# Norms of squares: the small term as a constant column beside the squares, and one norm's term added by VectorE

**Trace summary.** One profiled execution on the slowest core, in us unless ns is written; L12 is line 12 of the kernel. 1 busy time (PEld: TensorE's weight loads), 2 busy tenths in 40 slices (PEclk: granted clock), 3 DMA queues, 4 the chain that ended last, 5 costly groups with the idle time before them and its releaser, 6 DMA issues. The chain is left out here.

```text
span 3314.3 us, 65247 instructions
## 1 busy us (share of the span) xinstructions
PE 2648.8 (80%) x13412; PEld 1820.1 (55%) x13412; DVE 2424.9 (73%) x9721; ACT 1616.8 (49%) x3588; POOL 2501.0 (75%) x3006
## 2 busy tenths in 40 slices
PE   4999999999977777777775777677765999999996
PEld 2666666666654444444445666555543666565563
DVE  6999999999976666666666999766665666666664
ACT  3788888888863333333332332234443444444443
POOL 7888888888867777777766777578885577677674
PEclk9999999999995555555557999899997999999998
DMA  4433334344335455555545777555554233333331
GB/s 104 144 143 141 138 136 142 143 143 143 140 111 151 146 148 153 147 156 153 150 129 158 198 196 198 154 144 153 153 147 113 75 85 82 85 91 86 87 93 36
DMA packets 426227, 438.92 MB, mean 132 GB/s; under 512 B 124619, under 2 KB 282304, under 8 KB 426175
## 3 DMA queue, kind: packets, MB, share of 16 engines
q1 hardware_dynamic: 379325, 354.03, 34.4%
q0 software_dynamic: 43968, 83.05, 10.0%
q10 hardware_dynamic: 2882, 1.28, 0.2%
HBM read 237.28 MB, written 208.53 MB: 135 GB/s over the span
## 5 line engine op out<-in xcount | busy, mean ns | idle before, releaser
L754 POOL TENSOR_TENSOR rstd<-vv,neg_half 128x4 f32<-128x4 f32 x539 | 562.6, 1044 | 45.0
L795 POOL DMA_INDIRECT bA<-x_table,idx x392 | 380.5, 971 | 136.1 <-issue 108.5
L1735 DVE SCALAR_TENSOR_TENSOR sums<-mask,sums,ps 128x128 f32<-128x128 bf16 x980 | 309.5, 345 | 160.1 <-PE ps L1207 144.5
L947 ACT ACTIVATE square<-ps 128x512 f32<-128x512 f32 x294 | 177.5, 604 | 412.5 <-PE ps L1234 291.9
L1233 PE MATMUL ps<-w_center,sums 128*128 128x128 f32 x392 | 154.4, 497 | 190.5 <-DVE sums L1735 190.5
L826 POOL DMA_INDIRECT out<-bF,scat x196 | 196.8, 1004 | 142.6 <-ACT bF L938 97.8
L1032 ACT COPY xt<-ps 128x512 f32<-128x512 f32 x196 | 113.8, 581 | 307.6 <-PE ps L1102 278.2
L795 POOL DMA_INDIRECT bW<-x_table,idx x196 | 190.7, 973 | 91.1 <-issue 44.6
L826 POOL DMA_INDIRECT x_table<-bW,scat x196 | 200.5, 1023 | 74.2 <-issue 58.8
L1583 DVE TENSOR_REDUCE mv<-square 128x4 f32<-128x512 f32 x294 | 197.3, 671 | 79.2 <-ACT square L947 79.2
L1233 PEld LDWEIGHTS ps<-w_center,sums 128*128 128x128 f32 x392 | 97.3, 308 | 279.0 <-issue 233.0
(11 more groups left out here) (315 smaller groups left out, 7841.8 us busy)
## 6 DMA issues: line engine op xcount, KB each, us to landing
x_table<-bF SPq DMA_DIRECT2D x196, 256.0 KB, 2.0
x_table<-bW SPq DMA_DIRECT2D x98, 264.0 KB, 2.3
bA<-in_x SPq DMA_DIRECT2D x98, 256.0 KB
x_table<-bD SPq DMA_DIRECT2D x98, 256.0 KB, 2.4
out<-bO SPq DMA_DIRECT2D x98, 256.0 KB, 2.1
mask<-goes_on_line SPq DMA_DIRECT2D x196, 128.0 KB, 3.7
bS<-same_run SPq DMA_DIRECT2D x98, 256.0 KB
bC<-x_table SPq DMA_DIRECT2D x98, 256.0 KB
```

What stands on the lines that cost most here:

```text
L754: pool.tensor_tensor(rstd[n][u][:, 0, :], vv[n][u][:, 0, :], neg_half[:, 0:G], ALU.pow).then_inc(s[f"rs{m}"].sem, 1)
L795: pool.indirect_dma_start(out=buf[u][:, j, :], out_offset=None, in_=table_, in_offset=bass.IndirectOffsetOnAxis(ap=idx[u][:, col + j:col + ...
L947: act.activation(flat(target[u]), flat(ps[u][source]), ACT.Square).then_inc(done.sem, 1)
L1735: dve.scalar_tensor_tensor(sums[h][u][:, j, :], mask[u][:, j, :], before, ps[u][b][:, j, :], ALU.mult, ALU.add).then_inc(s["sums"].sem, 1)
```

**Starting point.**

- time, median of 3 runs: 3321.51 us (3320.69 to 3324.27)
- the profiled execution: 3316.05 us, its span 3314.3 us
- busy share of the span: TensorE 80%, GpSimd 75%, VectorE 73%, ScalarE 49%
- node stage, 600 to 900 us of the span: busy us of 300: TensorE 274.44, VectorE 276.16, GpSimd 264.06, ScalarE 242.11
- third edge stage, 2300 to 2500 us: busy us of 200: TensorE 141.98, VectorE 131.15, GpSimd 161.85, ScalarE 86.99
- GpSimd's power of 128x4 (line 754): 539 times, 1044 ns each
- GpSimd's scale and add of 128x4 (line 752): 539 times, 204 ns each
- VectorE's sum of squares (line 1583): 294 times, 671 ns each
- ScalarE's square (line 947): 294 times, 604 ns each

**Reference program.**

```python
def _layer_norm(f, gamma, beta):
    mu = jnp.mean(f, axis=-1, keepdims=True)
    var = jnp.mean(jnp.square(f - mu), axis=-1, keepdims=True)
    return (f - mu) * jax.lax.rsqrt(var + LN_EPS) * gamma + beta
...
mean = agg / jnp.maximum(cnt, 1.0)[:, None]
f = mean @ W_l + b_l + x @ W_r
f = jax.nn.gelu(f, approximate=False)
f = _layer_norm(f, gamma, beta)
return f + x
...
x = _layernorm(x + _L2_gnn_ref(x, edge_index, ...), axis=-1)
```

**Change tried.** For the norms of squares the tiles of squares get a 129th column that holds 4 * LN_EPS, written once at the start. ScalarE's square takes the scale (2 / sqrt(128) or 1 / sqrt(128)) and writes 128 of each 129 columns; VectorE sums all 129, so that the sum is already what the power needs, and GpSimd does the power alone. In the third edge stage the second norm, which is one of moments, keeps its add as an instruction, now on VectorE (`s2_variance`). The first edge stage's norm of squares uses the same tiles and sums only the first 128 columns.

```diff
--- before.py
+++ after.py
@@ -53,7 +53,7 @@
 SKIP = 1 << 20
 LAST_ROW = NODES_PAD - 1
 BN = 6
-SCALED = 27
+SCALED = 31
 SUMS = (G, 2 * G, G, G)
 
 
@@ -256,8 +256,9 @@
         bO = pair("bO", [P, G, D])
         bW = pair("bW", [P, G, W])
         gel = pair("gel", [P, G, D])
-        square2 = pair("square2_", [P, G, D])
-        square4 = pair("square4_", [P, G, D])
+
+        square2 = pair("square2_", [P, G, D + 1])
+        square4 = pair("square4_", [P, G, D + 1])
         ratio = pair("ratio", [P, G])
         newton = [pair(f"newton{n}_", [P, G]) for n in range(2)]
         root = pair("root", [P, G])
@@ -420,8 +421,8 @@
         pa = signals("w_mm w_copied", E)
         pp = signals("emb_in*32 h0_mm h0 h1_mm h1", PAIRS)
         pad = signals_by_buffer("w_st*16", E)
-        nd = signals("y0 st1 mv1 var1 rs1 v_rstd ratio x1 x2 tr xt f_mm gelu rows_mm fg_mm sq2 mv2 var2 rs2 xb y st3 mv3 var3 rs3 x3 "
-                                       "tr3 xt3 r_mm z_mm n_mm r_tanh z_tanh hn rh n ya yb tr4 sq4 mv4 var4 rs4 x", N)
+        nd = signals("y0 st1 mv1 var1 rs1 v_rstd ratio x1 x2 tr xt f_mm gelu rows_mm fg_mm sq2 mv2 rs2 xb y st3 mv3 var3 rs3 x3 "
+                                       "tr3 xt3 r_mm z_mm n_mm r_tanh z_tanh hn rh n ya yb tr4 sq4 mv4 rs4 x", N)
         ndd = signals_by_buffer("x_in*16 x1_st*16 x2_st*16 x3_st*16 x_st*16", N)
         seg = [signals(f"agg sums*{SUMS[k]}" + (" dcol mid scat" if k in (0, 3) else "") + (" S Sm" if k == 0 else ""), E)
                for k in range(4)]
@@ -432,7 +433,7 @@
         s0d = signals_by_buffer(f"xd_in*{16 * G} x_st*16 attr_in*16", E)
         s1 = signals("redirect=gelu tr xt up rh m0b m1 vr vr01 vr012 m2 h_mm y st1 mv1 var1 rs1 shift x", E)
         s1d = signals_by_buffer("w_in*16 x_in*16 x_st*16", E)
-        s2 = signals("tr xt l_mm r_mm gelu rows_mm fg_mm sq2 mv1 var1 rs1 xb y st2 mv2 var2 rs2 ends=trs shift x", E)
+        s2 = signals("tr xt l_mm r_mm gelu rows_mm fg_mm sq2 mv1 rs1 xb y st2 mv2 var2 rs2 ends=trs shift x", E)
         s2d = signals_by_buffer("x_in*16 x_st*16", E)
         s3 = signals("trs tr xt xt3 h_mm st1 mv1 var1 rs1 fg y relu gcol r_mm z_mm in_mm n_mm "
                                        "r_tanh z_tanh hn rh ni n ya yb yt tr4 st2 mv2 var2 rs2 shift x", E)
@@ -755,6 +756,16 @@
                 return stage
 
 
+            def power(n, s, m, values, ready):
+
+                def stage(g, u, use):
+                    apart(pool, *ready(g + 1))
+                    pool.tensor_tensor(rstd[n][u][:, 0, :], values(n, u), neg_half[:, 0:G], ALU.pow).then_inc(s[f"rs{m}"].sem, 1)
+                return stage
+
+            of_squares = lambda n, u: mv[n][u][:, :, 1]
+            of_variance = lambda n, u: vv[n][u][:, 0, :]
+
             tables_done(pool)
 
             pool.wait_ge(*su["empty"](1))
@@ -783,9 +794,9 @@
                 at(1, node_xb)
                 at(-1, node_y0)
                 at(0, node_rs1)
-                at(4, rsqrt(3, nd, 4, 1.0 / D, LN_EPS * 4.0))
+                at(4, power(3, nd, 4, of_squares, nd["mv4"]))
                 at(2, rsqrt(2, nd, 3, 1.0, LN_EPS / 4.0))
-                at(1, rsqrt(1, nd, 2, 4.0 / D, 4.0 * LN_EPS))
+                at(1, power(1, nd, 2, of_squares, nd["mv2"]))
 
             pipeline(pool, node_step, NODE_GROUPS, 4, -1)
             pool.wait_ge(*nd["y0"](N))
@@ -850,8 +861,8 @@
             slots_done(pool, 1)
 
             def s2_step(at):
-                at(4, rsqrt(1, s2, 2, 1.0, LN_EPS / 4.0))
-                at(3, rsqrt(0, s2, 1, 4.0 / D, 4.0 * LN_EPS))
+                at(4, power(1, s2, 2, of_variance, s2["var2"]))
+                at(3, power(0, s2, 1, of_squares, s2["mv1"]))
                 at(-1, gather_src(2, x2_table, seg[2]["agg"]))
 
             pipeline(pool, s2_step, EDGE_GROUPS, 4, -1)
@@ -940,11 +951,11 @@
                     last.then_inc(s["x"].sem, 1)
                 return stage
 
-            def square_of(source, target, ready, done, free):
+            def square_of(source, target, ready, done, free, scale=1.0):
                 def stage(g, u, use):
                     act.wait_ge(*ready(g + 1))
                     reuse(act, free, g)
-                    act.activation(flat(target[u]), flat(ps[u][source]), ACT.Square).then_inc(done.sem, 1)
+                    act.activation(target[u][:, :, 0:D], ps[u][source][:, :, :], ACT.Square, scale=scale).then_inc(done.sem, 1)
                 return stage
 
             def node_gelu(g, u, use):
@@ -967,12 +978,12 @@
                 at(1, node_gelu)
                 at(3, node_gate_z)
                 at(3, node_n)
-                at(1, square_of(1, square2, nd["rows_mm"], nd["sq2"], nd["mv2"]))
+                at(1, square_of(1, square2, nd["rows_mm"], nd["sq2"], nd["mv2"], 2.0 * D ** -0.5))
                 at(0, node_x2)
                 at(4, node_x)
                 at(2, node_xt3)
                 at(0, node_xt)
-                at(3, square_of(3, square4, nd["tr4"], nd["sq4"], nd["mv4"]))
+                at(3, square_of(3, square4, nd["tr4"], nd["sq4"], nd["mv4"], D ** -0.5))
 
             pipeline(act, node_step, NODE_GROUPS, 4)
             node_phase_done(act)
@@ -1048,7 +1059,7 @@
 
             def s2_step(at):
                 at(2, s2_gelu)
-                at(3, square_of(3, square2, s2["rows_mm"], s2["sq2"], s2["mv1"]))
+                at(3, square_of(3, square2, s2["rows_mm"], s2["sq2"], s2["mv1"], 2.0 * D ** -0.5))
                 at(1, copy_out(2, xt, s2["tr"], s2["xt"], s2["r_mm"]))
                 at(5, x_of(1, s2, 2, 2, bF, bA2, s2d["x_st"], root_end))
 
@@ -1452,6 +1463,9 @@
                 scaled(dve.memset(bW[u][:, :, D:W], 0.0))
             scaled(dve.memset(gate_into_row[:, :], 0.0))
             scaled(dve.memset(eps_4[:, :], 4.0 * LN_EPS))
+            for u in range(U):
+                scaled(dve.memset(square2[u][:, :, D:D + 1], 4.0 * LN_EPS))
+                scaled(dve.memset(square4[u][:, :, D:D + 1], 4.0 * LN_EPS))
             scaled(dve.memset(neg_eps_4[:, :], -4.0 * LN_EPS))
             scaled(dve.memset(ones3[:, :], 1.0))
 
@@ -1576,11 +1590,11 @@
                     last.then_inc(s[f"mv{m}"].sem, 1)
                 return stage
 
-            def sum_of_squares(n, squares, s, m, ready):
+            def sum_of_squares(n, squares, s, m, ready, width=D + 1):
 
                 def stage(g, u, use):
                     dve.wait_ge(*ready(g + 1))
-                    dve.tensor_reduce(mv[n][u][:, :, 1], squares[u][:, :, :], mybir.AxisListType.X, ALU.add).then_inc(s[f"mv{m}"].sem, 1)
+                    dve.tensor_reduce(mv[n][u][:, :, 1], squares[u][:, :, 0:width], mybir.AxisListType.X, ALU.add).then_inc(s[f"mv{m}"].sem, 1)
                 return stage
 
             def moments(n, source, s, m, ready):
@@ -1810,7 +1824,7 @@
                 at(0, select)
                 at(0, select_mean)
                 at(0, gate_logits)
-                at(1, sum_of_squares(0, square2, s0, 1, s0["sq2"]))
+                at(1, sum_of_squares(0, square2, s0, 1, s0["sq2"], D))
                 at(1, s0_fg)
 
             pipeline(dve, s0_step, EDGE_GROUPS, 3)
@@ -1908,6 +1922,10 @@
                 reuse(dve, s2["x"], g)
                 scale_add(0, u, bA2[u], ps[u][0], lambda j: bD[u][:, j, :]).then_inc(s2["y"].sem, 1)
 
+            def s2_variance(g, u, use):
+                dve.wait_ge(*s2["mv2"](g + 1))
+                dve.tensor_scalar(vv[1][u][:, 0, :], mv[1][u][:, :, 1], LN_EPS / 4.0, None, ALU.add).then_inc(s2["var2"].sem, 1)
+
             def s2_ends(g, u, use):
 
                 dve.wait_ge(*s2["rs2"](g + 1))
@@ -1925,6 +1943,7 @@
                 at(1, carry(2, [1], s2["l_mm"]))
                 at(4, moments(1, bA2, s2, 2, s2["y"]))
                 at(5, s2_shift)
+                at(4, s2_variance)
                 at(2, s2_xb)
                 at(3, sum_of_squares(0, square2, s2, 1, s2["sq2"]))
 
```

**Predicted.** The prediction took GpSimd's roots, which VectorE waits for, to bound the node stage and third edge stage. Its sum was 3321.5 - 15 (node) - 19 (third edge) = 3287 us, range 3268 to 3306.

**Outcome.** The edit saved 1.7% of the run time.

The time fell from 3321.10 us (median of 6 runs, 3316.01 to 3324.27) to 3262.98 us (median of 6, 3262.10 to 3264.20): ratio 0.983, 95% interval 0.9818 to 0.9841, a gain of 58 us. The forecast was 3287 us, 3268 to 3306. The profiled executions stand at spans of 3314.3 and 3260.4 us, 53.9 us apart; the one of before was about 5 us under its median.

The account below looks back on a forecast made before the run.

Parts of the forecast that it names:

- a ring: Node stage: GpSimd waits for the second norm's sum, VectorE for the first norm's root; one add leaves, about 15 us.
- the 0.16 us: Node stage: VectorE's wait per group for GpSimd's root, counted as the gain over 98 groups, about 15 us.
- A second ring: Node stage: VectorE waits about 0.5 us per group for hn through TensorE and ScalarE, unchanged, limiting the gain to 0.16 us.
- the way to a longer time: Rows of 129 slow ScalarE's square and VectorE's sum by some 0.1 us each: 3330 us; slower given 0.04.
- no gap but 0.18 us: Third edge stage: GpSimd is otherwise busy through each 7.75 us group; both adds leaving saves 0.56 us per group, 27 us.
- this cut from 27 to 19: Third edge stage: gain lowered to 19 us because some groups wait for gathered rows and TensorE is not far behind.
- VectorE's new add: Third edge stage: VectorE takes one small add, inside time in which it would wait anyway.
- 15 and 19: Forecast gains in us: 15 for the node stage, 19 for the third edge stage.

**Why the prediction was right in its direction and too small.**

The main cause of the 58 us: three of the four small adds that left GpSimd stood on what set the pace of a stage, and each of these was worth more than its run time of 0.19 us. In the third edge stage the two adds per group took 0.32 and 0.37 us from start to start, 32 us over the stage (368.5 to 336.6 us); two adds put back there that nobody reads or waits for took 29.9 us of it away again. In the node stage the add of the second norm held up VectorE by 0.27 us per group, and taking it out alone gained 26 us (906.4 to 880.3 us). The fourth norm's add, taken out alone, gained nothing there (906.1 us).

Point by point:

- *In the node stage GpSimd and VectorE wait for each other in a ring, and the change takes one add out of it.* Right. With the second norm's add alone taken out the stage fell to 880.3 us, with the fourth norm's alone it stayed at 906.1.
- *"So I count only the 0.16 us, over 98 groups: about 15 us."* This step failed in size: 26 us measured with that add alone; the whole change's profile shows 23.0, because TensorE's granted clock was 0.5 for 6.9 us of its last period. The 0.16 us is the idle time that the profile shows ahead of VectorE's instruction `root`, which waits for GpSimd's root of the first norm. In these rows an instruction of VectorE that has nothing to wait for starts ahead of the recorded end of the one before it; `root` now starts 0.09 us ahead. So a wait costs its idle time and the lost overlap, here 0.16 + 0.09 = 0.25 us, which is nearly all of the 0.27. The Trainium skill, Perfetto Trace Analysis, section "DVE / Act Engine Instruction (TENSOR_ADD, Activation, etc)", puts the reported end at the acknowledgement of the last write, while the next instruction may begin to fetch once execution is over; the trace agrees, with 0.09 us of overlap.
- *A second ring, through TensorE and ScalarE to the product hn that VectorE takes from ScalarE, is close behind and caps the gain.* Not as it was used: it took nothing of this gain. VectorE waits 0.5 us per group for hn before and after, and what it had waited for GpSimd came back in full. That no more is to be had from GpSimd there is right: with 1.3 us more per group taken off it the stage stayed at 880.4 us. That this second ring is what sets the pace then is not shown.
- *The sums and squares over 129 columns cost a few ns.* Right: VectorE's sum went from 671 to 674 ns, and ScalarE's square takes 604 ns in both. So the way to a longer time, 0.1 us more on each, did not come.
- *In the third edge stage GpSimd has no gap but 0.18 us; both adds leave it, 2 x 0.28 us, 27 us over 49 groups.* The mechanism is right: the first norm's add alone gave 18.8 us, the second's 13.3, and both together 31.9. The reading of the gaps and the size were not. GpSimd is also idle for 0.30 us between two gathers and for 0.07 and 0.09 us ahead of the two adds. The 0.28 us is from an add's start to the power's, and with the add most of the idle time ahead of it went too: 0.32 and 0.37 us.
- *"Some groups wait for gathered rows rather than for GpSimd, and TensorE is not far behind, so I take 19 us."* This step failed, and it is the largest miss: of the 13 us by which this stage was forecast too small, 8 are this cut from 27 to 19 and 5 the price of the adds. The cut had no row that gave its size. TensorE's wait for gathered rows was no second limit: GpSimd issues those gathers, so the rows come when GpSimd's string of instructions lets them. From the start of a group's last gather to TensorE's use of the rows the median is 2.65 us before and 2.66 after. When the string got shorter, TensorE's wait went from 65.4 to 40.5 us over the stage; with the two idle adds put back it was 69.2 us.
- *VectorE's new add fits in time in which it would wait.* Right: its wait at the end-of-run root, the product that it makes of the second norm's root, fell from 59.5 to 34.0 us and is still there. Moving that add from GpSimd to VectorE alone gained 13.3 us.

The terms as measured, 26 and 32 us, make 58, where 15 and 19 were forecast. That they meet the 58 us between the medians is in part luck: the two profiled spans are 53.9 us apart (the odd last period of the node stage takes 2.9 us of it and the rest of the span 1.0), and the runs of the kernel before go from 3316 to 3324 us, the profiled one 5 us under their median.

**What to carry to other kernels.**

Where an engine's string of instructions sets the pace, price one of them by the time from the start before it to the start after it, with and without it: a 128x4 add of 0.19 us on GpSimd was worth 0.32 to 0.37. Before a gain is cut down because another engine "waits for a DMA", look who issues that DMA: if it is the engine that is being relieved, the wait can shrink with it, as TensorE's did here from 65.4 to 40.5 us. Of two equal savings on GpSimd in the node stage only the one behind its wait on the ring counted, 26 us; the other made that wait longer.

**What the runs showed of the hardware.**

- Two powers of 128x4 in a row on GpSimd start 1.03 us apart with no gap, while an add between them, waited for or not, leaves a gap of 0.06 to 0.09 us on either side and makes it 1.38 to 1.40 us. The Trainium skill, GPSIMD Engine Reference, section "2.1 Instruction dispatch", has each instruction pass a software dispatcher on every core of the engine; the trace bears out a cost beyond run time, but two powers in a row do not show the gap. Whether the gap comes from the change of kind between neighbours was not tried.
- A wait within GpSimd for the add just ahead cost 0.02 us: 0.28 us from add to power with it, 0.26 without.
- Squares written by ScalarE into rows of 129 instead of 128 take the same 604 ns, and VectorE's sum over them 3 ns more.
- TensorE's granted clock fell to 0.5 (1.2 GHz) for 6.9 us inside the last period of the node stage in the profiled execution of the change, and that period took 11.10 us; with the clock at 1.0 up to the same mark it took 8.16 us in the kernel before. A pair of matmuls of 128x512 took 2.07 us at 0.5, and 1.12 us at 1.0 in the kernel with GpSimd's wide addition left out.
